# One scan over batches 0 to 2 and one over batch 3, with a new end, a new start and a split chunk 2

**Trace summary.** One profiled execution on the slowest core, in us unless ns is written; L12 is line 12 of the kernel. 1 busy time (PEld: TensorE's weight loads), 2 busy tenths in 40 slices (PEclk: granted clock), 3 DMA queues, 4 the chain that ended last, 5 costly groups with the idle time before them and its releaser, 6 DMA issues.

```text
span 88.5 us, 1835 instructions
## 1 busy us (share of the span) xinstructions
PE 79.1 (89%) x674; PEld 62.7 (71%) x674; DVE 71.3 (81%) x231; ACT 41.9 (47%) x72; POOL 20.3 (23%) x35
## 2 busy tenths in 40 slices
PE   3999997799999999999999999999999999999200
PEld 3997442377465896698866698999997899597100
DVE  0596999999967999999997999999991989990500
ACT  4115249968869999699794846000000330000320
POOL 3000503920495876134733000000000000000000
PEclk9999999999999999999999999999999999999965
DMA  0979995832049999998898600000000260008096
GB/s 14 269 252 296 289 147 20 33 38 77 0 74 177 178 181 188 183 191 145 151 182 147 119 4 0 0 0 0 7 0 0 63 174 7 0 0 228 25 282 176
DMA packets 12920, 9.55 MB, mean 108 GB/s; under 512 B 1136, under 2 KB 10736, under 8 KB 12912
## 3 DMA queue, kind: packets, MB, share of 16 engines
q0 software_dynamic: 2304, 4.20, 28.2%
q1 hardware_dynamic: 9248, 4.59, 24.4%
q10 hardware_dynamic: 1360, 0.66, 2.7%
HBM read 3.15 MB, written 2.10 MB: 59 GB/s over the span
## 4 chain that ended last, share of the span: by engine, by line
PE 87%; ACT 6%; issue 1%; ACTq 1%; POOL 1%; POOLq 0%
PE psO L472 16%; PE psF L445 10%; PE psM L425 8%; PE psM L472 8%; PE psT L472 8%; PE psF L508 7%; PE psF L448 6%; PE psF L452 5%; PE psF L449 5%; PE psT L401 4%; PE psO L499 3%; PE psO L481 2%; ACT g_sb L329 2%; ACT L329 1%; PE psT L499 1%; ACT x_sb L335 1%
## 5 line engine op out<-in xcount | busy, mean ns | idle before, releaser
L329 ACT ACTIVATE g_sb<-psF,b_sb 128x512 f32<-128x512 f32 x30 | 20.2, 690 | 18.2 <-PE psF L452 17.8
L472 PEld LDWEIGHTS psO<-w_sb,g_sb 128*128 128x128 f32 x128 | 15.3, 192 | 1.7 <-issue 1.4
L472 PE MATMUL psO<-w_sb,g_sb 128*128 128x128 f32 x128 | 15.9, 276 | 0.0
L445 PE MATMUL psF<-xT,w_sb 128*128 128x512 f32 x20 | 9.9, 601 | 1.2 <-ACT g_sb L329 1.1
L590 DVE BATCH_NORM_STATS2 stats<-x_sb 128x6 f32<-128x128 f32 x32 | 6.8, 277 | 4.1 <-DMA x_sb<-in_L_attn_x_dram 4.1
L225 POOL DMA_DIRECT2D x_sb<-xn x8 | 7.1, 892 | 10.2 <-DMA x_sb<-b_sb 10.2
L448 PE MATMUL psF<-xT_hi,w_hi 128*128 128x512 f32 x20 | 8.9, 445 | 0.1
L221 POOL DMA_DIRECT2D x_sb<-b_sb x8 | 8.9, 1226 | 0.3 <-issue 0.3
L449 PE MATMUL psF<-xT_hi,w_lo 128*128 128x512 f32 x20 | 7.9, 395 | 0.0
L452 PE MATMUL psF<-xT_lo,w_hi 128*128 128x512 f32 x20 | 7.9, 395 | 0.0
L508 PE MATMUL psF<-ident 128*128 128x128 f32 x34 | 6.5, 372 | 1.5 <-POOL ident L214 1.5
(11 more groups left out here) (79 smaller groups left out, 132.5 us busy)
## 6 DMA issues: line engine op xcount, KB each, us to landing
x_sb<-b_sb POOLq DMA_DIRECT2D x8, 256.0 KB, 5.2
x_sb<-xn POOLq DMA_DIRECT2D x8, 256.0 KB, 4.3
x_sb<-in_L_attn_x_dram SPq DMA_DIRECT2D x7, 256.0 KB, 5.3
out_dram<-x_sb SPq DMA_DIRECT2D x12, 128.0 KB, 2.0
w_sb<-in_L_ffn_w_dram SPq DMA_DIRECT2D x2, 256.0 KB, 4.8
out_dram<-x_sb ACTq DMA_DIRECT2D x4, 128.0 KB, 2.6
b_sb<-in_L_ffn_b_dram SPq DMA_DIRECT2D x1, 256.0 KB, 11.5
x_sb<-in_L_attn_x_dram SPq DMA_DIRECT2D x1, 128.0 KB, 2.5
```

Of the source, the lines that this page charges most:

```text
L329: nc.scalar.activation(g_sb[:, c, j], f_bank(j, c), ACT.Gelu, bias=b1_sb[:, c:c + 1]).then_inc(gelu_ready, 1)
L445: nc.tensor.matmul(bank, w1_sb[:, cols], xT[:, j // NT % 2, :, half * P:(half + 1) * P], start=True, stop=True).then_inc(f1_done, 1)
L472: nc.tensor.matmul(o_cols(j, g // 2)[:, (g % 2) * D:(g % 2 + 1) * D], g_sb[:, c, j, g * P:(g + 1) * P], w2_sb[:, c], start=first, stop=Fal ...
```

**Timings so far.**

| what | before |
|---|---|
| median of three runs | 90.22 us (89.94 to 90.7) |
| the profiled execution, its own time | 90.28 us |
| its span in the profile | 88.5 us |
| PE busy | 79.1 us (89%) |
| DVE busy | 71.3 us (81%) |
| ACT busy | 41.9 us (47%) |
| PE busy from 16 to 30 us | 13.99 of 14 us |
| PE busy from 30 to 66 us | 35.92 of 36 us |
| DVE busy from 30 to 66 us | 34.91 of 36 us |
| ACT busy from 16 to 30 us | 11.78 of 14 us |
| span left when PE ends its last matmul (82.3 us) | 6.2 us |

**Reference program.**

```python
xn = layernorm(x)                                   # eps 1e-5
# recurrent branch ("attn"), k = 32 lanes
M = (rms_norm(xn) @ W_m.T).reshape(B, T, k, 2, 2)
M = M / maximum(sqrt(sum(M * M over 2x2)), 1e-6)
S[:, t] = M[:, t] @ M[:, t-1] @ ... @ M[:, 0]       # prefix products of 2x2 matrices
h = (S @ v_vec).reshape(B, T, 2 * k)
attn = xn + out_scale * (h @ W_proj.T)
# feed-forward branch
ffn = gelu(xn @ w1 + b1) @ w2 + b2                  # 128 -> 512 -> 128
out = x + attn + ffn
```

**Change tried.** The scan now has a group of three batches and a group of one. Batch 3 gets a bank for each sequence (`LAST_BANKS`), its residual goes through PE for two sequences and through DVE for two, and ACT and SyncE (SP) both store. Statistics of chunk 0 come in two halves. Chunk 2 leaves `PLAIN`, so its first layer runs as three rounded matmuls and not as one in float32, and ACT normalises chunks 2 and 3 and no longer 5. Their scale comes from Newton steps on DVE (`early_scales`) and not from a square root on ACT. The lists of all engines are ordered anew; of them the core is shown.

```diff
-    NQ = 2
-    BQ = NB // NQ
-    NX = 5
+    GROUPS = ((0, 1, 2), (3,))
+    NQ = len(GROUPS)
+    NX = 4
...
-        O_BANKS = (psO, psT, psM, psO)
+        O_BANKS = (psO, psT, psM)
+        LAST_BANKS = (psF[:, 0], psF[:, 1], psO[:, 0], psO[:, 1])
...
-        LN_RUNS = [slice(0, 1), slice(1, 2), slice(2, 4), slice(4, NJ)]
+        LN_RUNS = [(slice(0, 1), slice(0, 2)), (slice(0, 1), slice(2, 4)), (slice(1, 2), slice(0, G)),
+                   (slice(2, 4), slice(0, G)), (slice(4, NJ), slice(0, G))]
-        PLAIN = (0, 1, 2)
-        DVE_XN, ACT_XN = (0, 1, 2, 3, 4), (5, 6, 7)
+        PLAIN = (0, 1)
+        DVE_XN, ACT_XN = (0, 1, 4, 5), (2, 3, 6, 7)
...
+            for g in range(2, G):
+                sp.wait_ge(y_ready[NB - 1], g - 1)
+                store_sequence(sp, g)
...
             std_dev(0)
             std_dev(1)
+            std_dev(2)
+            take_xT(0)
             round_w1()
-            take_xT(0)
+            floors(0)
             take_xT(1)
-            floors(0)
-            std_dev(2)
+            gelus(0, (0, 1))
             squares(0)
-            gelus(0)
+            gelus(0, (2, 3))
...
             gelus(7)
-            output(3, 0)
-            output(3, 1)
+            output_last(0)
+            output_last(1)
+            store_last(0)
+            store_last(1)
...
-                for r in range(2):
-                    nc.tensor.matmul(O_BANKS[b][:, r].rearrange("p (h g d) -> p h g d", h=NT, g=2), ident[:, :],
-                                     x_sb[:, NT * b:NT * (b + 1), 2 * r:2 * r + 2], start=False, stop=False,
-                                     skip_group_check=True)
+                for g in range(2):
+                    nc.tensor.matmul(LAST_BANKS[g][:, 0:NT * D].rearrange("p (h d) -> p h d", h=NT), ident[:, :],
+                                     x_sb[:, NJ - NT:NJ, g], start=False, stop=False, skip_group_check=True)
...
             ffn_out(4)
-            ffn_out(5, (0, 1, 2))
-            project(0)
-            ffn_in(7, (2,))
-            ffn_out(5, (3,))
+            ffn_out(5)
+            project(0, (0, 1))
             ffn_in(7, (3,))
+            project(0, (2,))
             ffn_out(6)
-            ffn_out(7, (0,))
-            add_residual(3)
-            ffn_out(7, (1, 2, 3))
-            project(1)
+            ffn_out(7, (0, 1))
+            add_residual()
+            ffn_out(7, (2, 3))
+            project(1, (0,))
...
+            def early_scales():
+                js = LN_RUNS[3][0]
+                dve.wait_ge(mv_ready, 4)
+                n = counted("rsqrt", rsqrt_step, nc.vector.tensor_scalar(early_sum[:, :, :], mv[:, js, :, 1], LN_EPS, None, ALU.add))
+                yield
+                dve.wait_ge(rsqrt_step, n)
+                last = yield from rsqrt(early_sum[:, :, :].rearrange("p j g -> p (j g)"),
+                                        rstd[:, js].rearrange("p j g -> p (j g)"), ev[:, 0], ev[:, 1], ev[:, 2], ev[:, 3])
+                last.then_inc(rstd_ready, 1)
+                yield
...
+            def output_last(g):
+                dve.wait_ge(turned, G * sum(len(bs) for bs in GROUPS))
+                for j in range(NJ - NT, NJ):
+                    dve.wait_ge(xn_added[j], 16)
+                nc.vector.tensor_tensor(x_sb[:, NJ - NT:NJ, g], LAST_BANKS[g][:, 0:NT * D].rearrange("p (h d) -> p h d", h=NT),
+                                        x_sb[:, NJ - NT:NJ, g], ALU.add).then_inc(y_ready[NB - 1], 1)
```

More of the change, by code:

```diff
@@ L44, in block_kernel @@
     out_v = out.rearrange("(g b) (h p) d -> b h p g d", g=G, p=P)
+    out_last = [out.rearrange("(g b) (h p) d -> g b p h d", g=G, p=P)[g, NB - 1] for g in range(G)]
     ctx = ExitStack()
@@ L94, in block_kernel @@
         winv = sb("winv", [P, T])
[L95 to L102, removed]
+        MT = [sb(f"MT{q}", [P, IJ, len(bs) * T]) for q, bs in enumerate(GROUPS)]
+        TREE = [sb(f"TREE{q}", [P, IJ, len(bs) * T]) for q, bs in enumerate(GROUPS)]
+        PR = [sb(f"PR{q}", [P, 2, 2, 2, T // 2]) for q in range(NQ)]
+        HP = [sb(f"HP{q}", [P, 2, 2, len(bs) * T // 2]) for q, bs in enumerate(GROUPS)]
+        HL = [sb(f"HL{q}", [P, 2, 2, len(bs)]) for q, bs in enumerate(GROUPS)]
+        h = [sb(f"h{q}", [P, 2, len(bs) * T + 1]) for q, bs in enumerate(GROUPS)]
         psT = ctx.enter_context(nc.psum_tensor("psT", [P, 2, CH], F32))
@@ L174, in floor_bank, with group_of, states, o_cols @@
             return b % 2
-        def o_cols(j, r):
-            return O_BANKS[j // NT][:, r, (j % NT) * 2 * D:(j % NT + 1) * 2 * D]
+        def group_of(b):
+            q = next(q for q in range(NQ) if b in GROUPS[q])
+            return q, GROUPS[q].index(b)
+        def states(q):
+            return sum(len(bs) + 1 for bs in GROUPS[:q + 1])
+        def o_cols(j, g):
+            half = j % NT
+            if j // NT == NB - 1:
+                return LAST_BANKS[g][:, half * D:(half + 1) * D]
+            return O_BANKS[j // NT][:, g // 2, (2 * half + g % 2) * D:(2 * half + g % 2 + 1) * D]
+        def store_sequence(eng, g):
+            eng.dma_start(out_last[g], x_sb[:, NJ - NT:NJ, g]).then_inc(out_stored, 16)
         def store(eng, b, r):
@@ L330, in gelus, with store_last @@
                                          bias=b1_sb[:, c:c + 1]).then_inc(gelu_ready, 1)
[L332 to L338, removed]
+            def output_last(g):
+                act.wait_ge(turned, G * sum(len(bs) for bs in GROUPS))
+                nc.scalar.copy(x_sb[:, NJ - NT:NJ, g], LAST_BANKS[g][:, 0:NT * D].rearrange("p (h d) -> p h d", h=NT)
+                               ).then_inc(y_act_ready, 1)
+            def store_last(g):
+                act.wait_ge(y_act_ready, g + 1)
+                store_sequence(act, g)
             act.dma_start(x_sb[:, 0, 2:4], x_v[0, 0][:, 2:4]).then_inc(x_loaded[0], 16)
@@ L470, in ffn_out, with add_residual, project @@
                     for g in range(G):
-                        first = j % NT == 0 and c == 0 and g % 2 == 0
-                        nc.tensor.matmul(o_cols(j, g // 2)[:, (g % 2) * D:(g % 2 + 1) * D],
-                                         g_sb[:, c, j, g * P:(g + 1) * P], w2_sb[:, c], start=first, stop=False,
+                        first = j % NT == 0 and c == 0 and (g % 2 == 0 or b == NB - 1)
+                        nc.tensor.matmul(o_cols(j, g), g_sb[:, c, j, g * P:(g + 1) * P], w2_sb[:, c], start=first, stop=False,
                                          skip_group_check=True)
-            def add_residual(b):
-                for j in range(NT * b, NT * (b + 1)):
+            def add_residual():
+                for j in range(NJ - NT, NJ):
                     pe.wait_ge(xn_added[j], 16)
-                for r in range(2):
-                    nc.tensor.matmul(O_BANKS[b][:, r].rearrange("p (h g d) -> p h g d", h=NT, g=2), ident[:, :],
-                                     x_sb[:, NT * b:NT * (b + 1), 2 * r:2 * r + 2], start=False, stop=False,
-                                     skip_group_check=True)
-            def project(q):
+                for g in range(2):
+                    nc.tensor.matmul(LAST_BANKS[g][:, 0:NT * D].rearrange("p (h d) -> p h d", h=NT), ident[:, :],
+                                     x_sb[:, NJ - NT:NJ, g], start=False, stop=False, skip_group_check=True)
+            def project(q, turns):
+                n = len(GROUPS[q])
                 if q == 0:
                     pe.wait_ge(wp_ready, 1)
[L489 to L493, removed]
+                pe.wait_ge(h_ready, states(q))
+                for turn in turns:
+                    if turn > 0:
+                        pe.wait_ge(turned, G * turn)
                     for half in range(NT):
@@ L496, in project @@
                             for g in range(G):
[L497 to L500, removed]
+                                bq = (turn + (n - 1) * (g % 2)) % n
+                                rows, start = slice(g * K, (g + 1) * K), bq * T + half * P + 1
+                                mm = nc.tensor.matmul(o_cols(NT * GROUPS[q][bq] + half, g),
+                                                      h[q][rows, i, start:start + P], wp_sb[rows, i],
                                                       start=False, stop=i == 1, skip_group_check=True)
                                 if half == NT - 1 and i == 1:
-                                    mm.then_inc(y_done[b][g // 2] if turn == 1 else turned, 1)
+                                    mm.then_inc(turned, 1)
             pe.wait_ge(ident_ready, 1)
@@ L590, in bn, with aggregate @@
                     nc.vector.bn_stats(stats[:, j, g], x_sb[:, j, g]).then_inc(bn_done, 1)
-            def aggregate(js):
-                for j in js:
-                    for g in range(G):
+            def aggregate(run):
+                js, gs = LN_RUNS[run]
+                for j in range(js.start, js.stop):
+                    for g in range(gs.start, gs.stop):
```

(183 more changed lines are left out.)

152 lines of the change are left out of this document (75 added, 77 removed).

**After the run.** Change in run time: -4.6%.

The changed kernel takes 86.1 us (median of four runs, 85.77 to 86.52) against 90.09 us before in the same comparison. The ratio is 0.9541, with a 95% interval of 0.9496 to 0.9585. The span of the profiled execution fell from 88.5 to 84.5 us.

The account below looks back on a forecast made before the run. The prediction took PE to bound the kernel, with DVE nearly as full. Gains of 4.7 us, less perhaps 0.5 us of waiting for DVE, left 4.2 us: 86.0 us, range 84.6 to 88.2.

Parts of the forecast that it names:

- The feared way to the other side: ACT, 84% busy and given more work, holds up GELU and PE; DVE ends both scans some 3 us late: 91.3 us.
- GELU first: At the start, ACT takes chunk 0's first GELUs before squaring, removing about 1.5 us of PE's 2 us pause.
- Chunk 2 split: In the first layer, three 0.23 us matmuls replace each plain 0.86 us block of chunk 2, saving 0.7 us on PE.
- Half of the residual: Near the kernel's end, PE's residual work is halved from 1.72 to 0.86 us.
- DVE as the brake: Added DVE work before the first scan's end makes PE wait perhaps 0.5 us there or at the last projection.
- The end: After the last matmul, ACT's serial copies and stores are shared with DVE and SP, saving about 1.6 us.
- turns of projection that move ahead: On PE, the four turns of projection stay, three of them earlier; no saving was given for this.

**Why the prediction was right.**

**The main cause.** Two halves make up the 4.0 us. The end behind PE's last matmul went from 6.24 to 4.20 us, and PE's last matmul moved from 82.26 to 80.3 us. The larger part of the first half is that batch 2 no longer leaves together with batch 3. The kernel before stored 1.05 MB after its last matmul, and the DMA engines were full at 281 to 285 GB/s from 84 to 87 us. With the four stores of batch 2 left out, and nothing else changed, it took 88.99 instead of 90.47 us, 1.4 us less by the ratio. The second half is for the most part two things: the first two GELUs moved ahead of the squares on ACT, which alone brought the kernel before from 90.47 to 88.93 us, again 1.4 us by the ratio, and half of the residual, 0.86 us.

**The total was right, 86.0 us forecast and 86.1 measured.** That they agree to 0.1 us is luck: for PE's last matmul the terms forecast 2.6 us (1.5, 0.7 and 0.86, less 0.5) and 1.96 us were measured, for the end behind it 1.6 us and 2.04 us were measured, and the two errors nearly cancel. The mechanism was right for the terms on PE and on DVE and wrong for the end. The feared way to the other side, ACT too full to feed PE, did not come: from 16 to 30 us ACT was busy for 13.10 of 14 us, and PE for 14.00.

**GELU first, forecast 1.5 us: right in kind, its net size in the changed kernel about 1.0 us.** The forecast took 1.5 us for PE's pause, but the timeline before shows a wait of 1.10 us. Where both kernels had done nearly the same work, at the start of the matrices of batch 1, PE was 1.0 us ahead (the group began at 24.00 us before and at 23.05 us after, with two blocks of 0.89 us more and two of 0.86 us less done). With the old order put back into the changed kernel it took 88.36 us, 1.9 us longer by the ratios and 2.2 us in the span. There all four first-layer blocks of chunk 1 stand ahead of the second layer, and PE waits twice for the late GELUs, 1.32 and 0.27 us; that this is why the move is worth more there is likely but not tested. DVE's scan slid by the same 2.2 us, since its chain hangs on PE's matrices of batch 1, so its wait hid none of it. The statistics of chunk 0 in two halves, to which the forecast gave nothing, brought nothing that shows: the first first-layer block began between 8.16 and 8.94 us in four profiles with them, and between 8.12 and 8.60 us in four without.

What moves with the first GELU is the load of its table. It took 1.28 us, and GELU began 1.29 us after the load did (10.83 and 12.12 us). The Trainium skill, in "ScalarE: Activation LUTs", section "What ACT_TABLE_LOAD costs", gives 1283 ns for the load, which agrees, and a drain that makes 2.66 us of every switch; no such further 1.38 us stands on ACT here.

**Chunk 2 split, forecast 0.7 us: the size on PE is right, its worth is open.** Twelve matmuls of 0.23 us in place of four blocks of 0.86 us are 0.64 us less. But these blocks come after 25 us, where DVE sets the pace. With chunk 2 in float32 again the changed kernel took 86.66 instead of 86.1 us, with ratios whose intervals overlap; its scan ended and its first projection began 0.2 us later, and its span was 0.2 us longer. So between nothing and 0.6 us of it reached the end.

**Half of the residual, forecast 0.86 us: right.** The group took 0.86 instead of 1.72 us, and PE's timeline shows no wait for another engine between the first projection and its end. With the old division of the end put back, whole residual included, PE's last matmul came 0.9 us later, counted from the first first-layer block.

**DVE as the brake, forecast 0.5 us: right in kind, and 0.6 us in size.** The forecast reckoned 3.4 us more work for DVE ahead of the first projection (4.2 us added, 0.8 us taken away). Up to the end of its first scan DVE was busy for 57.2 us before and for 60.5 us after, 3.3 us more. Because PE's matrices of batch 1 came 1.0 us earlier, the scan ended only 2.4 us later. PE, which had 1.6 us more work ahead of the projection, waited about 0.3 us, from some 66.2 to 66.50 us. Another 0.3 us of the lead were lost on the way, 0.25 us of it at the matrices of batch 2, which waited for DVE. What the forecast doesn't say is that DVE thereby becomes what bounds the kernel: the chain of waits, 87% PE before, now runs on DVE from 26 us until the states are ready at 66.4 us. Nor does its 0.5 us follow from the figures beside it, for 3.4 us against 2 us of slack and 2 us of idle time leave no wait; that it came close is partly luck.

**The end, forecast 1.6 us: the amount nearly right (2.04 us), the reason wrong.** This is the step that failed: "copy, two stores, copy, two stores, one after the other" on ACT was taken for what makes the end long. With that row of work put back into the changed kernel, and the whole residual with it, it took 87.31 us, 1.1 us longer by the ratios. In its profile the end grew by only 0.4 us, from 4.2 to 4.6 us, though ACT's last issue came 1.3 us later after the last matmul; the rest of the 1.1 us is the residual. What the prediction overlooked is the bytes. It counted the grouping only as turns of projection that move ahead, which leaves PE's sum as it was, and as a load on DVE. In fact the grouping takes half of the bytes out of the end.

**What the grouping is needed for besides.** With the whole new end in the kernel before, but still two batches and two, 89.94 us were measured, 0.4 us less than before. The bytes of batch 2 stayed in the end (6.0 us), and the last projection waited for the second scan, which ended at 79.63 us instead of 78.3 us, so that the shorter residual was worth nothing. Whether another order of work would do better with two and two stays open, since that kernel also moved one first-layer block between two turns of the first projection, and part of the scan's delay is due to that.

**The sum as measured,** by the profile: 1.0 us from the start, 0.64 us from chunk 2, less 0.3 us lost on the way and 0.3 us at the first projection, and 0.86 us from the residual make 1.9 us, against 1.96 us read at PE's last matmul. The two losses of 0.3 us are about what chunk 2 had brought. In the end, 2.04 us, the stores of batch 2 are worth about 1.4 us and the division of work about 0.4 us; some 0.2 us stay unexplained. All this rests on one profile of each kernel, and profiles of kernels with the same start differed by up to 0.8 us at their first first-layer block.

**What to carry to other kernels.**

Count the bytes that can only be stored after the last matmul, and read the DMA share there, before an engine's copies and issues are blamed for a long end: where the share was 1.0, dividing the copies and issues over two engines shortened the end by only 0.2 us (6.24 to 6.0 us), and leaving out half of the bytes by 1.3 us (6.24 to 4.9 us). Regrouping the work so that earlier outputs leave sooner takes bytes out of the end. On an engine that works in order, look for what stands ahead of the first instruction on which the bounding engine waits; one moved line at 13 us was worth 1.4 us at the end of the kernel before, where PE had hardly a pause left afterwards (busy 35.92 of 36 us from 30 to 66 us). After a change read the chain of waits anew: here it went over from PE to DVE between 25 and 66 us, and work taken off PE there, as with chunk 2, brought little that could be told from noise. A move that adds work to the second engine pays as long as that engine arrives where the two meet no later than the first one does, to within what was saved.

**What the runs showed of the hardware.**

Stores from two queues of 512-byte rows filled the 16 DMA engines at 281 to 290 GB/s on this one core, in four profiles. The Trainium skill, in "DMA: Bandwidth & Descriptors", section "Specifications", gives about 358 GB/s as the limit of HBM for one core; no run here came that high. The second pair of store issues on ACT took 1.13 us while SP issued four stores of its own, and 0.90 us without them, so issues on ACT take longer beside SP's. The time from the last store issue to the end of the span isn't fixed: in the changed kernel, with four stores issued at nearly the same time, it was 2.7 us (from 81.84 us on), and with the four stores spread over ACT's row of work it was 1.8 us, which is why a row of work 1.3 us longer cost only 0.4 us.
